# A two-layer transformer block: where ScalarE takes row exponentials and head sums in the local loop, and head transposes one a step

**Profile.** One profiled execution on the slowest core, in us unless ns is written; L12 is line 12 of the kernel. 1 busy time (PEld: TensorE's weight loads), 2 busy tenths in 40 slices (PEclk: granted clock), 3 DMA queues, 4 the chain that ended last, 5 costly groups with the idle time before them and its releaser, 6 DMA issues.

```text
span 2009.7 us, 41290 instructions
## 1 busy us (share of the span) xinstructions
PE 1741.1 (87%) x13574; PEld 1126.5 (56%) x13574; DVE 1106.2 (55%) x4381; ACT 1311.6 (65%) x2521; POOL 540.7 (27%) x548
## 2 busy tenths in 40 slices
PE   0689898999999898999989898999989898998652
PEld 0265656656565656656565655656565655656342
DVE  3454555656556665656556565656556565635432
ACT  1557676767767676767767676776767676764420
POOL 0201224232131324232131324232131324230354
PEclk9999999999999999999999999999999999999866
DMA  6101010101001010101101010101101010100312
GB/s 172 36 12 46 23 51 22 52 21 45 27 21 48 28 51 22 53 21 38 34 22 48 27 51 22 53 21 33 37 22 50 27 47 21 52 16 27 88 27 21
DMA packets 119025, 77.18 MB, mean 38 GB/s; under 512 B 18001, under 2 KB 111642, under 8 KB 118810
## 3 DMA queue, kind: packets, MB, share of 16 engines
q1 hardware_dynamic: 103722, 55.58, 9.7%
q0 software_dynamic: 15104, 18.97, 3.6%
HBM read 40.89 MB, written 35.73 MB: 38 GB/s over the span
## 4 chain that ended last, share of the span: by engine, by line
PE 75%; ACT 11%; issue 6%; DVE 4%; DMA 1%; POOL 1%; SPq 1%; POOLq 0%; ACTq 0%; DVEq 0%
PE bank L1498 11%; PE bank L1429 10%; PE bank L1449 9%; PE bank L1482 6%; PE bank L1478 5%; ACT probs L649 4%; PE bank L1520 4%; PE bank L1462 3%; PE bank L1599 3%; PE bank L1426 3%; PE bank L1439 2%; PE bank L1534 2%; PE bank L1612 2%; PE bank L1547 2%; PE bank L1527 2%
## 5 line engine op out<-in xcount | busy, mean ns | idle before, releaser
L649 ACT ACTIVATE probs<-bank,lift 128x512 f32<-128x512 f32 (+2 forms) x1024 | 589.4, 638 | 143.5 <-PE bank L1482 140.2
L563 POOL TENSOR_TENSOR small<-small,consts 128x4 f32<-128x4 f32 x64 | 65.6, 1025 | 1113.5 <-DVE small L937 441.1
L1449 PE MATMUL bank<-w,hid 128*128 x1920 | 255.6, 279 | 0.3 <-DVE acc L1114 0.3
L1449 PEld LDWEIGHTS bank<-w,hid 128*128 128x128 f32 x1920 | 231.3, 192 | 33.0 <-issue 32.9
L1429 PE MATMUL bank<-xsT_hi,w_parts 128*128 128x128 f16 x1920 | 219.7, 224 | 0.4
L675 ACT ACTIVATE hid<-bank 128x512 f32<-128x512 f32 x240 | 142.6, 601 | 111.3 <-PE bank L1429 110.9
L1429 PEld LDWEIGHTS bank<-xsT_hi,w_parts 128*128 x1920 | 173.1, 98 | 42.7 <-issue 3.9
L1429 PE MATMUL bank<-xsT_lo,w_parts 128*128 128x128 f16 x960 | 193.0, 221 | 0.0
L1498 PE MATMUL bank<-probs,V_g 128*32 128x512 f32 x1280 | 172.2, 610 | 0.0
L1478 PE MATMUL bank<-masks,ident 128*128 128x384 f16 (+2 forms) x640 | 165.5, 340 | 5.7 <-ACT probs L649 3.5
L572 POOL DMA_INDIRECT xs_d<-xn,slotn x128 | 141.8, 1108 | 44.4 <-issue 44.4
(11 more groups left out here) (250 smaller groups left out, 3395.7 us busy)
## 6 DMA issues: line engine op xcount, KB each, us to landing
xs<-xs_d SPq DMA_DIRECT2D x16, 960.0 KB, 5.4
y_d<-yo SPq DMA_DIRECT2D x48, 256.0 KB
x<-x_dram SPq DMA_DIRECT2D x16, 256.0 KB, 2.8
xn_d<-xn SPq DMA_DIRECT2D x16, 256.0 KB, 2.8
out_dram<-out_sb SPq DMA_DIRECT2D x16, 256.0 KB, 2.3
y_d<-yo SPq DMA_DIRECT2D x16, 192.0 KB
hid<-in_L_ffn_w_dram SPq DMA_DIRECT2D x1, 2048.0 KB
xs_d<-xn,slotn POOLq DMA_INDIRECT x128
```

The lines of the kernel that those rows point to most:

```text
L649: evac.inc(nc.scalar.activation(probs[:, unit % (3 * KVH), 0:n], b[:, 0:n], ACT.Exp, bias=lift[:, 0:1], scale=ATT_SCALE))
L1449: ins = nc.tensor.matmul(ybank[:, k * P:(k + 1) * P], hid[:, hid_slot(n), c * P:(c + 1) * P], w2[:, bass.ds(at[n] * HC + c * P, P)], start ...
```

**Starting point.**

| what | value |
|---|---|
| time, median of 3 | 2013.51 us (2012.9 to 2017.65) |
| profiled execution, its own time | 2011.5 us |
| its span in the profile | 2009.7 us |
| TensorE matmul busy | 1741.1 us (87%) |
| ScalarE busy | 1311.6 us (65%) |
| VectorE busy | 1106.2 us (55%) |
| TensorE's granted clock, mean | 0.961 of full speed |
| chain that ended last | PE 75%, ACT 11%, issue 6%, DVE 4% |

**Task.**

```python
xn = _layernorm(x)
x = x + _L0_attn_ref(xn, ...) + _L0_ffn_ref(xn, ...)
xn = _layernorm(x)
x = x + _L1_attn_ref(xn, ...) + _L1_ffn_ref(xn, ...)

# first layer, attention
x = x + global_latent_attn(rmsnorm(x, norm1_w), ...)      # causal
x = x + local_gqa_attn(rmsnorm(x, norm2_w), ...)          # 0 <= i - j < 32

# second layer, attention
scores = jnp.einsum('bqd,bkd->bqk', q_rot, k_rot) / jnp.sqrt(d)
attn = jax.nn.softmax(jnp.where(causal[None], scores, -jnp.inf), axis=-1)
return jnp.einsum('bqk,bkd->bqd', attn, v)
```

**Change tried.** In the local loop, ACT takes the row exponential of steps 5, 10, 15 and 20 as the first thing of its step, ahead of the `probs` exponentials, the copy to `oparts` and the copies of turned expert tiles; its copy `prT` stays where it was. ACT copies a block's sums to `oparts` in the next block's first step instead of its second; TensorE's `turn_sums` stays two steps into the block. VectorE makes `xsT_lo` of the third tile group in step 23, behind the block's `divide`, instead of step 22. In the global loop the four head transposes and their copies for the local attention, two each in steps 19 and 21, now go one each in steps 18 to 21, on TensorE and on ACT. The arithmetic is the same.

```diff
--- before.py
+++ after.py
@@ -117,7 +117,7 @@
 
 
 A_RANKS, A_TURN_Y2, A_PROJECT_L, A_TURN_L1, A_LOGITS, A_VALUES = 2, 1, 3, 10, 12, 14
-A_HEADS, A_ROT, A_L_RANKS, A_CWT, A_TILES = (19, 21), (24, 28), 27, 30, 34
+A_HEADS, A_ROT, A_L_RANKS, A_CWT, A_TILES = (18, 19, 20, 21), (24, 28), 27, 30, 34
 A_SECONDS = {0: 4, 1: 5, 4: 6, 6: 7, 13: 8, 15: 9, 18: 10, 20: 11, 32: 12, 36: 13, 38: 14}
 B_SCORES, B_TURN_PROBS, B_PV = (1, 6, 11, 16), (5, 10, 15, 20), (8, 13, 18, 22)
 B_TURN_X, B_PROJECT_G, B_TILES = 7, 9, (20, 22)
@@ -126,10 +126,12 @@
 
 
 A_USES = {A_RANKS: [("ranks", 0, 0, 1)], A_TURN_Y2: [("y2T", -1, 0, 1)], A_PROJECT_L: [("proj_l", -1, 0, 3)], A_TURN_L1: [("xn1T", -2, 0, 1)],
-          A_LOGITS: [("logits", -2, 0, 1)], A_VALUES: [("v1", -2, 0, 1)], A_HEADS[0]: [("heads_l", -1, 0, 2)], A_HEADS[1]: [("heads_l", -1, 2, 2)],
+          A_LOGITS: [("logits", -2, 0, 1)], A_VALUES: [("v1", -2, 0, 1)], 
           A_ROT[0]: [("rot", -2, 0, 2)], A_ROT[1]: [("rot", -2, 2, 2)], A_L_RANKS: [("l_ranks", -2, 0, 1)], A_CWT: [("cwT", 0, 0, 1)],
           A_TILES: [("tiles", 0, 0, 1)]}
 AB_USES = [("shared", 0, 0, HC), ("hid", 0, 0, 4)]
+for _h, _i in enumerate(A_HEADS):
+    A_USES[_i] = [("heads_l", -1, _h, 1)]
 B_USES = {B_TURN_X: [("xnT", 1, 0, 1)], B_PROJECT_G: [("proj_g", 1, 0, 2)], B_TILES[0]: [("tiles", 0, 1, 1)], B_TILES[1]: [("tiles", 0, 2, 1)]}
 for _name, _steps in (("l_scores", B_SCORES), ("prT", B_TURN_PROBS), ("l_pv", B_PV)):
     for _q, _i in enumerate(_steps):
@@ -688,6 +690,14 @@
                 b = full(name, s, t)
                 evac.inc(nc.scalar.activation(dst[:, :, t * P:(t + 1) * P], as16(b), ACT.Copy))
 
+            def row_exps(l, qt):
+                n = (qt + 1) * P
+                act.wait_ge(l_max.sem, l_max.at(l, qt + 1))
+                if qt == 0:
+                    act.wait_ge(l_recip.sem, l_recip.at(l, 0))
+                l_exp.inc(nc.scalar.activation(pr1[:, qt % 2, 0:n], pr1[:, qt % 2, 0:n], ACT.Exp, bias=top[:, 1, qt:qt + 1],
+                                               scale=L1_SCALE, accum_out=psums[:, 0, qt:qt + 1]))
+
             def segment_a(k):
                 s, m, l = k, k - 1, k - 2
                 if has(s):
@@ -727,8 +737,7 @@
                         copy_out(("v1", l, 0), v1[:, :, :].rearrange("p t d -> p (t d)"), 0, LEN)
                     if has(m) and i in A_HEADS:
                         h = A_HEADS.index(i)
-                        heads_copy("heads_l", m, 2 * h, QKT_l)
-                        heads_copy("heads_l", m, 2 * h + 1, QKT_l)
+                        heads_copy("heads_l", m, h, QKT_l)
                     if has(l) and i in A_ROT:
                         j = A_ROT.index(i)
                         for h in range(2):
@@ -760,11 +769,13 @@
                     exps_l(m, 1)
                 for i in range(UNITS_L):
                     b, g = LOCAL_UNITS[i]
+                    if has(l) and i in B_TURN_PROBS:
+                        row_exps(l, B_TURN_PROBS.index(i))
                     if has(m):
                         if i % 2 == 0 and i + 2 < UNITS_L:
                             exps_l(m, i + 2)
                             exps_l(m, i + 3)
-                        if b and g == 1:
+                        if b and g == 0:
                             oparts_copy(local_block(m, b - 1, seqs), LOCAL[b - 1][1], local_unit(m, KVH * b - 1, seqs))
                     if has(s + 1) and i == B_TURN_X:
                         u = full("xnT", s + 1, 0)
@@ -792,11 +803,6 @@
                     if has(l) and i in B_TURN_PROBS:
                         qt = B_TURN_PROBS.index(i)
                         n = (qt + 1) * P
-                        act.wait_ge(l_max.sem, l_max.at(l, qt + 1))
-                        if qt == 0:
-                            act.wait_ge(l_recip.sem, l_recip.at(l, 0))
-                        l_exp.inc(nc.scalar.activation(pr1[:, qt % 2, 0:n], pr1[:, qt % 2, 0:n], ACT.Exp, bias=top[:, 1, qt:qt + 1],
-                                                       scale=L1_SCALE, accum_out=psums[:, 0, qt:qt + 1]))
                         copy_out(("prT", l, qt), prT[:, qt % 2, :, :].rearrange("p t n -> p (t n)")[:, 0:n], 0, n)
                     if has(l) and i in B_PV:
                         qt = B_PV.index(i)
@@ -1321,7 +1327,7 @@
                         tiles_low(s, 1)
                     if has(l) and i == 21:
                         l1_recip(l, 3)
-                    if has(s) and i == 22:
+                    if has(s) and i == 23:
                         tiles_low(s, 2)
                 if has(m):
                     oT_copy(local_block(m, BLOCKS_L - 2, seqs), *LOCAL[-2][0:2])
@@ -1661,8 +1667,7 @@
                         l1_values(l)
                     if has(m) and i in A_HEADS:
                         h = A_HEADS.index(i)
-                        turn_heads("heads_l", m, 2 * h, stacked_l)
-                        turn_heads("heads_l", m, 2 * h + 1, stacked_l)
+                        turn_heads("heads_l", m, h, stacked_l)
                     if has(l) and i in A_ROT:
                         j = A_ROT.index(i)
                         l1_project(l, 2 * j)
```

**Effect.** The kernel now needs 5.4% less time.

| what | before | after |
|---|---|---|
| time, median | 2013.2 us | 1903.74 us |
| span of the profiled execution | 2009.7 us | 1901.8 us |
| TensorE matmul busy | 1741.1 us (87%) | 1708.4 us (90%) |
| ScalarE busy | 1311.6 us | 1303.2 us |
| VectorE busy | 1106.2 us | 1105.0 us |

The ratio of the times is 0.9455, with a 95% interval of 0.9431 to 0.9479: 109.5 us are gone, where 41 were forecast. The page shows the same number of instructions, 41290, and TensorE's matmuls, the same 13574, are busy for 32.7 us less.

What follows compares the result with a forecast made beforehand. TensorE's work was taken to bound the kernel outside the local loop, ScalarE's order inside it. Savings of 30, 25 and 6 us sum to 61; a third given back leaves about 41: 1972 us, range 1943 to 2000.

Steps and rivals of the forecast that it cites:

- Row exponentials: Local loop, steps 10 and 20: exponential moved ahead of probs and tile copies saves 2.2 us a pass, some 30 us.
- Sum copies: Block sums copied a step sooner, so TensorE finds them done: 25 of 36.8 us saved; the global loop's waits stay.
- Head transposes: Global loop: spreading them saves about half of TensorE's 11.9 us wait for the last copied one, 6 us.
- The give-back: Local loop: later probs and tile copies can hold ring banks, and VectorE's order binds; a third is given back.
- The way to the other side: At the earlier sum copy ScalarE waits, stalling the ring: net 1 us a pass, 2028 us; slower by over 0.3%: 0.07.

**Why the prediction was wrong: the direction held, the size was 2.7 times too small.**

**The main cause.** In the kernel before, TensorE stood idle several times in each local loop because two engines that take their work in order had an operation that it was waiting for behind others that it did not need yet. On ScalarE these were the second layer's row exponential (behind probs and tile copies) and the copy of a block's sums (behind the same and the exponential). The idle time cost its own length, 77.3 us of waits that are gone, and it brought TensorE's clock down for the matmuls behind it, 32.7 us of busy time that is gone. With these two orders alone changed the kernel took 1934.4 us instead of 2011.5, 77 us of the 109.5. On VectorE it was the division of the sums, behind the low part of an expert tile group; moving that low part one step later took the kernel from 1934.4 to 1904.6 us, another 30 us. The head transposes, one a step instead of two, gave 0.9 us, within the measurement.

**What failed, in short.** The forecast was 61 us of shorter waits less 20 us given back, 41 us in all. It had no term for the clock (32.7 us, the largest miss), it took back 20 us for a collision with VectorE's order that the change itself removed, and it had the waits 16 us too small.

**Row exponentials: mechanism right, term too small.** The prediction took 2.2 us a pass, 30 us in all, from two places in the chain of waits of one loop. TensorE's wait for them fell from 64.5 to 21.4 us, 43.1 us. With this part alone the kernel took 1965.5 us, 46 us less. By steps, over 16 passes, TensorE's idle time before the transposes of these rows fell from 21.7 to 7.5 us in step 10, about what was taken for it, and from 30.4 to 1.6 us in step 20, about twice what was taken: there the chain's rows had only the 1.1 us of the two tile copies, but ScalarE had also stood 0.84 us for TensorE's transposes of the tile, with the exponential queued behind. In step 15, where the exponential was already first, 8.0 us stayed, as the prediction said; 4.5 us stayed in step 5.

**Sum copies: right, a little too small.** 25 us were taken; the wait fell from 36.8 to 4.3 us, 32.5 us. So almost none of it belonged to the global loop, against what the prediction held. With this part alone the kernel took 1974.4 us, 37 us less.

**Head transposes: wrong.** Half of 11.9 us was taken for them. The wait is 11.9 us in 15 places before and after. With these transposes put back to two a step, the kernel took 1904.6 us beside 1903.7.

**The give-back: a step that failed.** The prediction gave back a third, 20 us, since a shorter loop would run into VectorE's order, the division ahead of a block's output transpose. It took VectorE to be nearly full where TensorE idles most, 4.34 us of 5, but that row is not the place: in the 4 us in which TensorE was busy least, 1.42 us, VectorE was busy for only 1.69. It was its order and not its load that made the division late. That collision is real. With ScalarE's two new orders and VectorE's old one, TensorE waited 20.0 us for the divided sums, 13.0 more than before. With the low part in its old place the kernel took 30 us more. But the change itself holds the cure, the low part of the third tile group behind the division instead of ahead of it; the diff showed it and the sum had no term for it. In the whole change this wait is 0.9 us. What did come back is 4.4 us of waiting for the copy of the turned rows.

**The clock: a term that was not in the sum, and the largest miss.** The matmuls did the same work in 1708.4 us of busy time instead of 1741.1, 32.7 us less. Before, at the end of a loop, TensorE was busy 0.79 and 0.63 us in two stretches of 2 us, and then the granted clock fell to 0.57 and 0.58 for the next two, that is mostly the lower of its two levels, 1.2 GHz. After, the least busy stretch at the same place has 1.68 us and the clock stays at 1.00. An estimate from the mean clocks agrees: (1 - 0.961) x 2009.7 less (1 - 0.974) x 1901.8 is 78.4 - 49.4 = 29 us. The Trainium skill, in "TensorE: Matmul & The Clock Gate", Part 1, says that the throttled state is the default and that activity of the engine releases it; by that rule closing idle time pays twice, and the trace agrees. That the clock has a price of its own was measured with ScalarE's order left as it was: in a kernel that had only VectorE's order changed, 24 transposes a pass that nothing reads, put into the idle time, brought it from 1993.7 to 1976.9 us, and the clock of the middle of the run from 0.98 to 1.00. So in that kernel the falls cost at least about 17 us, net of what the filling costs. That nearly all of the 32.7 us is clock shows matmul by matmul: those that had the full clock in the traces before and after took the same time, to within 0.5 us in sum. In the middle of the run, 200 to 1720 us, the kernel before spent 65 us at the lower clock and the kernel after none; at half speed that is an estimate of 32 us.

**How the parts add up.** By the traces, 43.1 + 32.5 + 6.1 - 4.4 = 77.3 us of waits and 32.7 us of busy time make 110.0 us, and the span fell by 107.9. The forecast's sum, 61 us before the give-back, had 16 us too little for the waits and nothing for the clock; 2013.5 less 110.0 is 1903.5 us, beside 1903.7 measured. The range ended at 1943 us.

**The way to the other side.** That ScalarE would stand at the earlier sum copy until TensorE had the products happened next to nowhere: with that copy alone moved, ScalarE's waits for the products grew from 11.1 to 13.9 us over the whole run, and the kernel still gained 37 us. In one loop read after the change it has no idle time before any of the operations from the row exponential to the turned rows.

**What to carry to other kernels.**

Where an engine works strictly in order, ask of each operation who waits for it: a copy of half a microsecond that the bottleneck engine is waiting for belongs ahead of others that feed a later step. When several engines each hold up the same engine at the same place, read every line of the diff for the next one in the chain: the gain of the first reorder is partly turned into a wait for the second until that one is moved as well. And look at the granted clock in short stretches behind each idle spell of TensorE, since a spell that is closed can give back slowed matmuls besides the wait.

**What the runs showed that was not expected.**

The clock fell without one long idle spell. In the loop read from the trace before, TensorE's longest idle time ahead of the fall was 2.03 us; in the 4 us before it, TensorE was busy for 1.42.

More matmuls made the kernel faster: 13950 instead of 13574, 2003.2 us instead of 2011.5 (ratio 0.9938 to 0.9972), and beside VectorE's new order 1976.9 instead of 1993.7 us. The added matmuls filled idle time and kept the clock up for those that follow.

The length of a wait in the list understated what it was worth here: moving the low part of the third tile group one step later on VectorE was worth 18 to 20 us alone, against 7.0 us of listed wait, and 29.8 us behind ScalarE's new order, against a wait that fell from 20.0 to 0.9 us. In that second case TensorE's busy time fell as well, from 1719.5 to 1707.8 us, which with 19.1 us of wait makes 30.8. Part of this busy time lies ahead of 200 us, where the lower clock took 37 us in one trace and 7 in the other; whether the order causes that part is open.
